# A two-phase kernel: where its weight products are read, how its batch-norm statistics are merged, and when its scan blocks are loaded

**Profiler page.** How to read it: one execution, slowest core, us unless ns; L and a number is a source line. 1 busy time by engine, 2 the same in 40 slices (tenths; PEclk the granted TensorE clock), 3 DMA queues, 4 the chain that set the end, 5 groups by cost and what they waited for, 6 DMA issues and landing times.

```text
span 1588.7 us, 33677 instructions
## 1 busy us (share of the span) xinstructions
PE 1443.8 (91%) x6381; PEld 989.1 (62%) x6381; DVE 1353.0 (85%) x5707; ACT 1334.1 (84%) x2740; POOL 1131.4 (71%) x1052
## 2 busy tenths in 40 slices
PE   2899999999999999999999999999799998697561
PEld 1566666666666666666666666666466665475341
DVE  3799999999999999999999999999599985695464
ACT  2799999999999999999999999999699985595461
POOL 3777777777777777777777777777477763099676
PEclk9999999999999999999999999999899999799996
DMA  2345555555554445544555444554745555889999
GB/s 72 110 154 160 159 159 159 159 159 159 159 159 159 159 159 159 159 159 158 159 157 159 159 157 158 156 160 158 279 159 186 185 160 159 332 342 417 419 399 381
DMA packets 129740, 306.54 MB, mean 193 GB/s; under 512 B 22048, under 2 KB 22176, under 8 KB 129696
## 3 DMA queue, kind: packets, MB, share of 16 engines
q1 hardware_dynamic: 128976, 305.22, 57.2%
q10 hardware_dynamic: 720, 0.86, 0.2%
HBM read 204.80 MB, written 101.20 MB: 193 GB/s over the span
## 4 chain that ended last, share of the span: by engine, by line
PE 82%; DMA 7%; POOL 2%; issue 2%; ACT 1%; SPq 1%; DVE 1%; POOLq 0%; DVEq 0%; ACTq 0%
PE bank L367 27%; PE bank L346 10%; PE bank L351 9%; PE bank L353 9%; PE bank L352 9%; PE bank L358 7%; PE bank L413 7%; PE bank L437 4%; DMA out<-arena 3%; DMA out<-ahead 2%; POOL arena L814 1%; DMA rs_rows<-rs_turn 1%; ACT tail L731 1%; DMA ahead<-w_x 1%; DMA arena<-rs_rows 1%
## 5 line engine op out<-in xcount | busy, mean ns | idle before, releaser
L367 PE MATMUL bank<-arena,value_T 128*128 128x512 f32 x1024 | 483.0, 594 | 0.0
L788 POOL TENSOR_TENSOR arena<-arena,ln_rows 128x512 f32<-128x512 f32 x128 | 164.4, 1285 | 250.7 <-ACT arena L687 250.7
L469 DVE BATCH_NORM_STATS2 st<-arena 128x6 f32<-128x128 f32 x1536 | 317.3, 273 | 24.9 <-DMA arena<-in_x_t 12.8
L351 PE MATMUL bank<-y_hi,key_lo 128*128 128x512 f32 x512 | 323.4, 632 | 0.0
L367 PEld LDWEIGHTS bank<-arena,value_T 128*128 128x128 f32 x1024 | 184.5, 190 | 133.7 <-issue 123.2
L346 PE MATMUL bank<-ident,arena 128*128 128x128 f32 x1536 | 233.8, 275 | 36.6 <-ACT arena L694 22.6
L687 ACT ACTIVATE arena<-arena,shift,rs_a 128x128 f32<-128x128 f32 x512 | 209.8, 482 | 30.8 <-DVE shift L502 28.7
L346 PEld LDWEIGHTS bank<-ident,arena 128*128 128x128 f32 x1536 | 188.0, 143 | 75.1 <-ACT arena L694 17.2
L799 POOL TENSOR_TENSOR rs_b<-veps_b,neg_half 128x8 f32<-128x8 f32 x132 | 217.4, 1647 | 10.5 <-POOL veps_b L796 0.2
L777 POOL TENSOR_TENSOR rs_a<-veps_a,neg_half 128x8 f32<-128x8 f32 x129 | 211.0, 1636 | 14.5 <-POOL veps_a L773 6.6
L694 ACT ACTIVATE arena<-arena,shift,rs_a 128x128 f32<-128x128 f32 x512 | 210.0, 482 | 4.1 <-DVE shift L516 4.1
(11 more groups left out here) (112 smaller groups left out, 2937.2 us busy)
## 6 DMA issues: line engine op xcount, KB each, us to landing
arena<-rs_rows SPq DMA_DIRECT2D x132, 512.0 KB, 4.8
arena<-in_x_t SPq DMA_DIRECT2D x128, 256.0 KB, 4.6
arena<-in_x_c SPq DMA_DIRECT2D x128, 256.0 KB, 5.0
x_prime<-arena SPq DMA_DIRECT2D x128, 256.0 KB, 2.0
w_x<-arena SPq DMA_DIRECT2D x128, 256.0 KB, 4.7
arena<-x_prime SPq DMA_DIRECT2D x36, 512.0 KB, 10.1
out<-arena SPq DMA_DIRECT2D x36, 512.0 KB, 11.1
ahead<-x_prime SPq DMA_DIRECT2D x28, 512.0 KB, 10.1
```

What stands on the lines that cost most here:

```text
L351: pe.matmul(bank, lo, m_hi, start=True, stop=False)
L367: return pe.matmul(p_kv[:, :], value_T[:, j * C:(j + 1) * C], hid[j], start=(j == 0), stop=(j == HB - 1))
L469: s_ = dve.bn_stats(st[k][:, 6 * j:6 * j + 6], tile[:, j * C:(j + 1) * C])
```

**Old kernel.**

| what | value |
|---|---|
| time, median of 3 | 1587.82 us |
| profiled execution | 1590.49 us, span 1588.7 us |
| TensorE busy | 1443.8 us (91%) |
| VectorE busy | 1353.0 us (85%) |
| ScalarE busy | 1334.1 us (84%) |
| GpSimd busy | 1131.4 us (71%) |
| chain that ended last | TensorE 82%, DMA 7%, GpSimd 2%, issue 2% |
| read, written | 204.80 MB, 101.20 MB |

**Task.**

```
def block(t):                          # t: tokens x 128 channels, in fp32
    t   = ln(t, ln0_g, ln0_b)
    att = silu(ln(t, ln1_g, ln1_b)) @ W_out.T
    t   = t + att
    wht = ln(t, ln2_g, ln2_b) @ W_whiten.T
    k   = square(relu(wht @ W_key.T))                  # 512 hidden
    return t + sigmoid(wht @ W_recep.T) * (k @ W_value.T)

x = x + 2 * block(ln_c(x))              # the second call works on swapped rows and columns: the same per token
t = tokens(x)                          # 4 images of 16384 tokens, 128 channels
Wx = ln_t(t) @ W.T                     # B=4 x T=16384 x 128
Wx = batch_norm(Wx over all tokens) * gamma + beta
scan over T: y = sigmoid(Wx[:, s] + y @ V.T)           # T positions in order
out = t + ys
```

**Change tried.** The copies of the weight products move from between steps 0 and 1 of VectorE into its steps 1 and 2. The statistics of the first 120 tiles are merged after step 131, and their mean, variance and count are written over the second half of the last of them, so that the last merge reads that triple and the eight tiles that follow. The loads of the 7 blocks ahead (two each) are issued one per step, in 14 steps from 32 tiles before the end, where they were issued together 16 tiles before the end. The stores of the scan use 4 semaphores in place of 16, and each is waited for two steps later, in the last steps too. ScalarE applies Silu to one element before phase 1.

```diff
+    BN_EARLY, BN_LAG = 120, 11
...
-        def phase1(eng, step, start=0):
-
-            for i in range(start, FIRST):
+        def phase1(eng, step, after=None):
+
+            for i in range(0, FIRST):
                 step(0, i)
...
             for i in range(FIRST + LOOP_END, NT + LAG):
                 step(0, i)
+                if after and i == after[0]:
+                    after[1]()
...
+        def first(base, n):
+
+            return isinstance(base, int) and base + n == 0
...
-            with nc.Fori(16, NT - 16 - UNROLL + 1, UNROLL, engines=[sp.engine], hint_back_edge=True) as base:
+            with nc.Fori(16, NT - 32 - UNROLL + 1, UNROLL, engines=[sp.engine], hint_back_edge=True) as base:
                 for m in range(UNROLL):
                     load_and_store(base, m)
 
-            for s in range(AHEAD):
-                for k in range(TPS):
-                    sp.wait_ge(wx_stored[k], 16 * (s + 1))
-                    sp.wait_ge(xp_stored[k], 16 * (s + 1))
-                load_wx(s)
-                load_xp(s)
-            tails = iter(range(L - WARM, L))
-            for m in range(NT - 16, NT + 11):
+            for k in range(TPS):
+                sp.wait_ge(wx_stored[k], 16 * AHEAD)
+                sp.wait_ge(xp_stored[k], 16 * AHEAD)
+            for m in range(NT - 32, NT + 11):
                 load_and_store(0, m)
+                if m < NT - 32 + 2 * AHEAD:
+                    s = (m - NT + 32) // 2
+                    load_xp(s) if m % 2 else load_wx(s)
                 n = m - 10 - 3
...
-                sp.dma_start(columns(out, s), xp_step(s)).then_inc(out_done[s % SLOTS], 16)
+                sp.dma_start(columns(out, s), xp_step(s)).then_inc(out_done[s % 4], 16)
...
                 e = s - 2
+                if e >= 0:
+                    sp.wait_ge(out_done[e % 4], 16 * (e // 4 + 1))
                 if e >= 0 and e + SLOTS < L:
-                    sp.wait_ge(out_done[e % SLOTS], 16 * (e // SLOTS + 1))
                     load_xp(e + SLOTS)
...
+            def early_moments():
+
+                dve.wait_ge(bn_ok, BN_EARLY)
+                dve.bn_aggr(bn_mv[:, :], bn_parts[:, 0:6 * BN_EARLY]).then_inc(bn_dve, 1)
+                dve.wait_ge(bn_dve, 1)
+                triple = bn_parts[:, 6 * BN_EARLY - 3:6 * BN_EARLY]
+                dve.memset(triple[:, 0:1], float(BN_EARLY * N)).then_inc(bn_dve, 1)
+                dve.tensor_copy(triple[:, 1:2], bn_mv[:, 0:1]).then_inc(bn_dve, 1)
+                dve.tensor_scalar(triple[:, 2:3], bn_mv[:, 1:2], float(BN_EARLY * N), None, ALU.mult).then_inc(bn_dve, 1)
+
+            def prepare_products():
+                dve.wait_ge(weights_in, 16 * 5)
+                dve.wait_ge(pe_prep, 1)
+                dve.tensor_copy(key_wT, p_ha[:, :]).then_inc(dve_prep, 1)
...
+                dve.tensor_copy(wf_T[:, :], p_xp[:, 0:C]).then_inc(dve_prep, 1)
+
+            def prepare_halves():
+                dve.wait_ge(pe_prep, 2)
+                dve.tensor_copy(hid_bias[:, :], p_kv[:, 0:HB + 1]).then_inc(dve_prep, 1)
...
+                dve.tensor_tensor(rec_lo[:, :], p_wx[:, 0:C], rec_hi[:, :].bitcast(f32), ALU.subtract).then_inc(dve_prep, 1)
...
                     dve.scalar_tensor_tensor(out=shift1[:, :], in0=means("1"), scalar=-1.0, in1=rs_a[(n2 + PAIR_A) % 2][:, BLK:2 * BLK],
                                              op0=ALU.mult, op1=ALU.mult).then_inc(shift1_ok, 1)
+                if first(base, n2):
+                    prepare_halves()
...
                     mean_var("0")
+                if first(base, n1):
+                    prepare_products()
...
-            step(0, 0)
-            dve.wait_ge(weights_in, 16 * 5)
-            dve.wait_ge(pe_prep, 1)
-            dve.tensor_copy(key_wT, p_ha[:, :]).then_inc(dve_prep, 1)
...
-            phase1(dve, step, 1)
+            phase1(dve, step, (BN_EARLY + BN_LAG, early_moments))
...
-            dve.bn_aggr(bn_mv[:, :], bn_parts[:, :]).then_inc(bn_dve, 1)
-            dve.wait_ge(bn_dve, 1)
+            dve.wait_ge(bn_dve, 4)
+            dve.bn_aggr(bn_mv[:, :], bn_parts[:, 6 * BN_EARLY - 3:]).then_inc(bn_dve, 1)
+            dve.wait_ge(bn_dve, 5)
...
+            act.wait_ge(pool_prep, 3)
+            act.activation(table_first[:, :], neg_half[:, 0:1], ACT.Silu)
             phase1(act, step)
```

More of the change, by code:

```diff
@@ L115, in metaformer_kernel @@
         bn_bias = sb("bn_bias", 1)
-        sigmoid_first = sb("sigmoid_first", 1)
+        table_first = sb("table_first", 1)
         zero_warm = sb("zero_warm", B * (1 + CH))
@@ L152, in metaformer_kernel @@
         tail_in = sems("tail_in", WARM)
-        wx_in, xp_in, out_done = sems("wx_in", SLOTS), sems("xp_in", SLOTS), sems("out_done", SLOTS)
+        wx_in, xp_in, out_done = sems("wx_in", SLOTS), sems("xp_in", SLOTS), sems("out_done", 4)
         z_mm, pre_ok, y_ok = sems("z_mm", G), sems("pre_ok", G), sems("y_ok", G)
@@ L319, in _ @@
                 e = s - 2
+                if e >= 0:
+                    sp.wait_ge(out_done[e % 4], 16 * (e // 4 + 1))
                 if e >= 0 and e + SLOTS < L:
-                    sp.wait_ge(out_done[e % SLOTS], 16 * (e // SLOTS + 1))
                     load_xp(e + SLOTS)
-            for s in range(SLOTS):
-                sp.wait_ge(out_done[s], 16 * (L // SLOTS))
+            for s in out_done:
+                sp.wait_ge(s, 16 * (L // 4))
             sp.wait_ge(flag_ok, 1)
@@ L476, in mean_var @@
                 s_.then_inc(aggr_ok[k], 1)
+            def early_moments():
[10 more added lines that the diff above has]
+                dve.tensor_copy(key_wT, p_ha[:, :]).then_inc(dve_prep, 1)
+                dve.tensor_copy(rec_wT, p_hb[:, 0:C]).then_inc(dve_prep, 1)
+                dve.tensor_scalar(key_g, p_ha[:, :], g2, None, ALU.mult).then_inc(dve_prep, 1)
+                dve.tensor_scalar(rec_g, p_hb[:, 0:C], g2, None, ALU.mult).then_inc(dve_prep, 1)
+                dve.tensor_copy(wf_T[:, :], p_xp[:, 0:C]).then_inc(dve_prep, 1)
+            def prepare_halves():
+                dve.wait_ge(pe_prep, 2)
+                dve.tensor_copy(hid_bias[:, :], p_kv[:, 0:HB + 1]).then_inc(dve_prep, 1)
+                dve.tensor_scalar(tanh_half[:, :], p_kv[:, HB:HB + 1], 0.5, None, ALU.mult).then_inc(dve_prep, 1)
+                dve.tensor_copy(key_hi[:, :], p_hc[:, :]).then_inc(dve_prep, 1)
+                dve.tensor_copy(rec_hi[:, :], p_wx[:, 0:C]).then_inc(dve_prep, 1)
+                dve.wait_ge(dve_prep, 11)
+                dve.tensor_tensor(key_lo[:, :], p_hc[:, :], key_hi[:, :].bitcast(f32), ALU.subtract).then_inc(dve_prep, 1)
+                dve.tensor_tensor(rec_lo[:, :], p_wx[:, 0:C], rec_hi[:, :].bitcast(f32), ALU.subtract).then_inc(dve_prep, 1)
             def step(base, m):
@@ L596, in _ @@
             dve.tensor_tensor(bn_scale[:, :], gamma, bn_small[:, 1:2], ALU.mult).then_inc(bn_dve, 1)
-            dve.wait_ge(bn_dve, 3)
+            dve.wait_ge(bn_dve, 7)
             dve.tensor_tensor(bn_small[:, 2:3], bn_mv[:, 0:1], bn_scale[:, :], ALU.mult).then_inc(bn_dve, 1)
-            dve.wait_ge(bn_dve, 4)
+            dve.wait_ge(bn_dve, 8)
             dve.tensor_tensor(bn_bias[:, :], beta, bn_small[:, 2:3], ALU.subtract).then_inc(bn_ready, 1)
@@ L717, in step @@
                     act.activation(gate, p_u[:, :], ACT.Silu, bias=b1, scale=g1).then_inc(gate_ok, 1)
+            act.wait_ge(pool_prep, 3)
+            act.activation(table_first[:, :], neg_half[:, 0:1], ACT.Silu)
             phase1(act, step)
-            act.activation(sigmoid_first[:, :], neg_half[:, 0:1], ACT.Sigmoid)
+            act.activation(table_first[:, :], neg_half[:, 0:1], ACT.Sigmoid)
             act.wait_ge(bn_ready, 1)
@@ L803, in _ @@
             phase1(pool, step)
-            pool.wait_ge(bn_dve, 2)
+            pool.wait_ge(bn_dve, 6)
             pool.tensor_tensor(bn_small[:, 1:2], bn_small[:, 0:1], neg_half[:, 0:1], ALU.pow).then_inc(bn_pool, 1)
```

**Outcome.** The edit saved 1.3% of the run time.

The changed kernel takes 1567.14 us, the median of 4 runs (1566.15 to 1567.83), against 1587.82 us before (4 runs, 1587.35 to 1589.93). The ratio is 0.9867, with a 95% interval from 0.985 to 0.9884: 18 to 24 us less. The profiled execution took 1566.15 us.

What follows compares the result with a forecast made beforehand. VectorE was taken to bound the start, piled-up loads to stall the long loop, and transfers to bound the scan. Start, loop and drain sum to 1587.8 - 9.5 - 13 + 0.5 = 1565.8 us; predicted 1566 us, range 1561 to 1573.

Steps and rivals of the forecast that it cites:

- this pile: Long loop, 14 block loads issued at once: two steps take 14.5 us over normal; one load per step removes nearly all.
- The start: Start of the kernel: weight products read inside VectorE's steps 1 and 2 bring the first shift forward, about 9.5 us off.
- The price of single loads: Long loop, the 14 steps with one load more: 1.5 us lost, since the row loads have little slack; net gain 13 us.
- The strongest way to the other side: Rival: each single load delays 14 steps by 1.6 us, drain loses 4, start's gain swallowed; about 1596 us; slower: 0.02.
- The drain: Last tiles: final merge saves 3.3 us, early merge delays the last tile by about 3.8 us; net 0.5 us lost.
- The scan: After the drain: bound by transfers from its first store on, so it follows that store; gated last stores cost nothing.

**Why the prediction was right, and where its terms were off.**

**The outcome and its main cause.** The kernel became 20.7 us faster (1587.82 to 1567.14 us), 1566 us were predicted, in a range from 1561 to 1573. The larger part, 14.5 us in the traces, came from issuing 14 loads of 512 KB one per step instead of all together. The prediction put 14.5 us on this pile. Piled up, the loads stand ahead of the next tile's input in the same queue: at 407 GB/s they take 18.0 us, VectorE waited 12.77 us for that input, and two steps took 34.41 us instead of 19.9. With one load per step the same stretch takes 19.91 us. Piling them up again 16 steps earlier cost 13.1 us (1580.23 us), so it is the pile and not its place.

By the Trainium skill, "DMA: Bandwidth & Descriptors", section "Queues, rings and completion order", a queue's descriptors are consumed in ring order on each DMA engine. The trace agrees: the input, issued behind the pile, landed 14.3 us after its issue, where the median is 4.6.

**The start: right.** The prediction said that VectorE held back the first tile while it copied the weight products, and that 9.5 us would go. The first shift moved from 20.01 to 10.36 us, and every tile of the loop stood 9.57 us earlier. With the copies put back between steps 0 and 1 the kernel took 1575.94 us, 8.8 more. The first copies fit whole into a wait for GpSimd, the second stand behind what ScalarE needs next. The early Silu that came with the change has no part in it that can be seen: the table load that it moved cost 0.1 us at most.

**The price of single loads: wrong, 1.5 us were put on it and it was nothing.** The prediction held that the loads which carry the row factors had little slack, so that 14 more loads would each cost a little. The load that it had in mind was the wrong one. The queue issues a step's row factors ahead of the extra load, and they landed 4.3 to 5.4 us after their issue with it as without it; it is the next tile's input that stands behind, and that lands 4.9 to 5.7 us before it is read. One load of 512 KB needs 1.3 us at 407 GB/s. With one in each step 2.2 to 4.8 us of the slack were left, and each step kept its 9.77 to 10.13 us while the rate rose from 158 to 212 GB/s. With the loads in two piles of seven the kernel lost 6.8 us, and the waits (2.88 and 3.95 us for 9.0 us of transfers) give a slack of 5 to 6 us as well. The strongest way to the other side, in which every load stalls its step by its own 1.6 us, failed for the same reason; no run shows the 1.6. (Its sum has the drain at a net loss of 0.5 us, where its own 4 lost and 3.3 saved make 0.7.)

**The drain: the mechanism right, its size not.** The prediction said that the early merge stands ahead of the last tile's low half and delays it by its own 3.8 us, against 3.3 us saved at the end, for a net loss of 0.5. The saving was 3.24 us. The delay was 4.75 us, more than the merge's work, because of a term that was not in the sum. TensorE had to wait 2.97 us for that tile, which came 3.2 us later than it would have behind the products ahead of it; the granted clock then fell to 0.55, and the products up to the next round (from 1310.89 to 1315.07 us) took 4.18 us instead of 2.60, another 1.6 us. The net loss was 1.5 us up to the scale and bias. With the early merge left out the kernel took 1565.25 us, 1.9 us less than with it, and in its trace the scale and bias came 1.3 us earlier. With the same merge four steps later, behind step 135, where VectorE waits for a transfer, the kernel took 1561.86 us, 5.3 less: the idea pays, at another place.

By the Trainium skill, "TensorE: Matmul & The Clock Gate", section "What's actually happening", the array has two clocks, 1.2 and 2.4 GHz, and recent activity sets which one is granted. The trace agrees: 1.00 up to the end of the wait of 2.97 us, 0.55 in the 3.5 us behind it, and 0.97 after. In the trace with the merge moved, where TensorE did not wait there, the clock stayed at 1.00.

**The scan: right in kind.** The prediction said that the scan follows its first store, and that holding back the last stores costs nothing. The first store was issued 22.85 us earlier. With the merge moved, the bias came 5.5 us earlier and so did the total (5.3 us). The prediction had the scan bound by transfers from its first store on. From 1480 to 1510 us the traces bear it out: 419 GB/s, and TensorE busy for 15.8 of the 30 us. In the first 49 us of the scan's stores TensorE is busy throughout as well, beside 373 to 417 GB/s, and which of the two sets the pace there was not tried. With the stores on 16 semaphores again the time was 1566.91 us, the same.

**How the total came so close.** By luck in part: the two missed terms had opposite signs, 1.5 us too much for the loads and 1.0 us too little for the drain. In the traces the terms add up to -9.6 - 14.5 + 4.75 - 3.24 = -22.6 us. The timed medians give -20.7, with an interval of 18 to 24. The traces say more because the two profiled executions lie apart by 24.3 us: that of the kernel before took 1590.49 us, 2.7 above its median, and that of the changed kernel 1566.15 us, 1.0 below. Of the 24.3 us, 22.6 are these terms and 0.3 lie between the bias and the first store; the other 1.5 are the scan, which needed 193.0 to 195.0 us in the eight traces. Why one execution differs from the next by so much these runs do not show.

**What to carry to other kernels.**

Prefetches for a later phase should be fed in one per step, sized against the slack of the loads that the current step waits for; read that slack from the time between a load's landing and its first reader, or from one stall, as the bytes in front divided by the rate less the wait (here 5 to 6 us either way). Look in the queue's order at which load stands behind the prefetch. Two per step were not tried; with one, 2.2 us of the slack were left in the tightest step. Work that is moved off the end of a program goes into a wait that the trace shows, and not only "into the drain": the same 3.4 us cost 4.75 at one place and nothing four steps later. Where a delay leaves TensorE idle, allow for a slower clock behind it as well (here 1.6 us).

**What was not expected of the hardware.**

Behind a wait of TensorE of 2.97 us its granted clock was 0.55 for 3.5 us, and a delay of 3.2 us became one of 4.75. Such a wait does not always do this: with the loads in two piles of seven, TensorE stood idle for 2.10 us at the first and 2.21 us at the second; the clock was 0.66 for the 5 us behind the first and stayed at 1.00 behind the second.

How fast TensorE's products run in the filling of the pipeline differs between executions and is worth about 1 us. The first hidden products (128x512) took 0.63 us in the traces of before and of the changed kernel and 0.40 us in that of the merge moved behind step 135, whose w_x products stood 1.11 us earlier from then on, though its first shift was not earlier (10.43 us, and 10.36). The granted clock goes with it where it is recorded: 0.50 from 40 to 48 us in the changed kernel, 1.00 from its first record at 43.4 us on with the merge moved. The trace of before has no record of the clock ahead of 57.9 us, and the column reads 1.00 there although products took 0.63 us, so at the start of a trace the durations are the surer reading.
